# The l2 norm's inverse root: Ln and Exp on ScalarE become Sqrt on ScalarE and a reciprocal on VectorE

### What is the reference?

```python
def l2norm(t):
    return t / jnp.clip(jnp.linalg.norm(t, axis=-1, keepdims=True), 1e-12)

h = shift_token(x)
qkv = h @ wqkv                       # 1024 -> 3 * 512
q, k, v = jnp.split(qkv, 3, axis=-1)
q, k, v = (to_heads(q), to_heads(k), to_heads(v))   # 8 heads of 64
q = l2norm(q) * qs
k = l2norm(k) * ksc
q, k = rotary_xpos(q, k)
o = local_attention(q, k, v)
```

### What was edited?

In the first loop of `_qk_chain`, ScalarE's Ln becomes Sqrt, and its Exp with scale -0.5 becomes a reciprocal on VectorE over the same tile. The clip at 1e12 and everything else stay.

```diff
             p.task("scalar", lambda e, c=c, pb=pb: e.activation(
-                ROWS[:, pb, :], psq[:, pb, :], AF.Ln),
+                ROWS[:, pb, :], psq[:, pb, :], AF.Sqrt),
                 reads=(f"psq{pb}",), writes=(f"LNR{pb}",),
-                tag=f"f{l}.l2ln{m}.{c}")
-            p.task("scalar", lambda e, pb=pb: e.activation(
-                ROWS[:, pb, :], ROWS[:, pb, :], AF.Exp, scale=-0.5),
-                reads=(f"LNR{pb}",), writes=(f"LNR{pb}",), tag=f"f{l}.l2ex{m}.{c}")
+                tag=f"f{l}.l2sq{m}.{c}")
+            p.task("vector", lambda e, pb=pb: e.reciprocal(
+                ROWS[:, pb, :], ROWS[:, pb, :]),
+                reads=(f"LNR{pb}",), writes=(f"LNR{pb}",), tag=f"f{l}.l2rc{m}.{c}")
             p.task("vector", lambda e, c=c, pb=pb: e.tensor_scalar(
                 RSTDB[:, pb, c * 512:(c + 1) * 512], ROWS[:, pb, :], 1e12,
                 None, op0=ALU.min),
```

### What does the profiler show before the change?

How to read it: one execution, slowest core, us unless ns; L and a number is a source line. 1 busy time by engine, 2 the same in 40 slices (tenths; PEclk the granted TensorE clock), 3 DMA queues, 4 the chain that set the end, 5 groups by cost and what they waited for, 6 DMA issues and landing times. The chain is left out here.

```text
span 3911.6 us, 34958 instructions; the slowest of 8 cores (3896.1 to 3911.6 us)
## 1 busy us (share of the span) xinstructions
PE 2667.6 (68%) x11773; PEld 1159.6 (30%) x11952; DVE 1154.4 (30%) x2173; ACT 891.0 (23%) x1586; POOL 204.4 (5%) x262
## 2 busy tenths in 40 slices
PE   1287795895934456665698998544665567989982
PEld 1222342342411123332243343111333312433332
DVE  3512541110123444345211111234444352111113
ACT  2322011342112134451210010221344402101100
POOL 0000000000000000000011011100000001111100
PEclk8588897897966665557799999766655578999995
DMA  5200003103431000000355556100000004565467
GB/s 125 81 11 1 1 1 61 26 1 65 140 118 22 11 11 1 1 1 11 38 67 61 62 67 63 33 11 11 11 1 1 2 10 51 68 60 63 59 73 242
DMA packets 213606, 170.29 MB, mean 44 GB/s; under 512 B 97573, under 2 KB 193976, under 8 KB 208312
## 3 DMA queue, kind: packets, MB, share of 16 engines
q0 software_dynamic: 200896, 119.59, 21.6%
q1 hardware_dynamic: 12536, 48.44, 4.1%
HBM read 237.26 MB, written 25.17 MB: 67 GB/s over the span
## 5 line engine op out<-in xcount | busy, mean ns | idle before, releaser
L1215 PE MATMUL pa<-N,W1B 128*128 128x512 bf16 x1392 | 337.5, 384 | 70.6 <-DMA W1B<-w1ag 69.7
L1177 PE MATMUL px<-PROD,W2B 128*128 128x512 bf16 x1378 | 321.0, 386 | 52.1 <-DMA W2B<-w2cb 49.9
L1227 PE MATMUL pg<-N,W1B 128*128 128x512 bf16 x1364 | 330.1, 381 | 3.8 <-issue 2.5
L1239 DVE TENSOR_TENSOR PROD<-pa,GEB 128x1024 bf16<-128x1024 f32 x88 | 107.8, 1225 | 630.6 <-ACT GEB L1234 630.6
L1338 PE MATMUL pS<-KP,QP 64*128 64x512 bf16 (+2 forms) x448 | 151.2, 421 | 161.8 <-ACT PB L1367 120.4
L611 PE MATMUL psim<-KF,QT 128*128 128x512 bf16 x1004 | 223.0, 382 | 51.3 <-DVE QT L593 50.3
L893 PE MATMUL pqkv<-ABF,WQKV 128*128 128x512 bf16 x750 | 195.8, 423 | 65.9 <-DVE ESC L840 47.1
L1359 DVE TENSOR_REDUCE small<-pS 128x1 f32<-128x640 f32 (+4 forms) x256 | 182.5, 737 | 188.1 <-PE pS L1345 184.4
L1234 ACT ACTIVATE GEB<-pg,B1G 128x1024 bf16<-128x1024 f32 x88 | 98.1, 1115 | 553.3 <-PE pg L1227 553.3
L1405 PE MATMUL pPT<-ident_bf,PB 128*128 128x128 bf16 x1120 | 144.0, 311 | 97.4 <-DVE PB L1383 97.4
L1215 PEld LDWEIGHTS pa<-N,W1B 128*128 128x128 bf16 x1408 | 138.7, 99 | 239.6 <-issue 77.5
(11 more groups left out here) (139 smaller groups left out, 2907.2 us busy)
## 6 DMA issues: line engine op xcount, KB each, us to landing
W1B<-w1ag POOLq DMA_DIRECT2D x88, 512.0 KB, 5.9
W2B<-w2cb POOLq DMA_DIRECT2D x32, 704.0 KB, 7.8
XT<-x SPq DMA_DIRECT2D x16, 512.0 KB, 4.3
xn_scr<-XNW POOLq DMA_DIRECT2D x16, 512.0 KB, 3.9
WH<-W_hidden POOLq DMA_DIRECT2D x8, 1024.0 KB, 31.8
XNB<-xn_scr SPq DMA_DIRECT2D x8, 1024.0 KB, 6.5
s_scr<-SB POOLq DMA_DIRECT2D x8, 1024.0 KB, 8.4
XF<-xn_scr SPq DMA_DIRECT2D x8, 1024.0 KB, 23.4
```

Of the source, the lines that this page charges most:

```text
L1177: e.matmul(px[:, pb, :], W2B[:, s2, k, :], PROD[:, k, cc * 512:(cc + 1) * 512], start=(k == 0), stop=False)
L1215: e.matmul(pa[:, mp, cc * 512:(cc + 1) * 512], W1B[:, sl, k, 0:128], self.N2[:, k, nh0 + cc * 512:nh0 + (cc + 1) * 512], start=(k == 0), s ...
L1227: mm = e.matmul(pg2[:, mp, cc * 512:(cc + 1) * 512], W1B[:, sl, k, 128:256], self.N2[:, k, nh0 + cc * 512:nh0 + (cc + 1) * 512], start=(k ...
```

### How fast was the old version?

| | |
|---|---|
| time, median of 2 runs | 3914.84 us (3914.32 to 3915.35) |
| profiled execution, time and span | 3913.22 us, 3911.6 us |
| spans of the 8 cores | 3896.1 to 3911.6 us |
| busy over the span: TensorE, VectorE, ScalarE | 2667.6, 1154.4, 891.0 us |
| mean granted TensorE clock | 0.780 |
| ROWS<-psq (Ln), x64 | 37.4 us, 584 ns each |
| ROWS<-ROWS (Exp), x64 | 40.2 us, 629 ns each |
| RSTDB<-ROWS (minimum), x64 | 26.8 us, 418 ns each |
| VectorE idle before RSTDB<-ROWS | 238.0 us, released by ROWS (Exp) |
| 1210 to 1270 us: TensorE, VectorE, ScalarE busy | 28.66, 22.91, 13.29 us of 60, clock 0.66 |

### Faster or slower?

The kernel now needs 4.9% more time.

The changed kernel is slower: ratio of its time to that of the kernel before 1.0489, 95% interval 1.0435 to 1.0544. Its executions lie at 4094.96 to 4099.63 us, with one more at 4154.57 us, those of the kernel before at 3913.97 to 3916.74 us; the middles of the two ranges, 4097.3 and 3915.4 us, are 182 us apart, a ratio of 1.0465. (In some executions of any kernel the cores of a die run at a lower granted clock and take several per cent longer; these are left out of every comparison here, while the one of 4154.57 us, with all cores a little low at 0.755 to 0.761, is counted in the 1.0489 and makes its interval wide.)

A forecast was written before the change was run, and what follows sets the result against it. A serial chain of VectorE, TensorE and ScalarE steps, not TensorE's throughput or the weights, was taken to bound the q and k projection; 64 periods, each about 3.65 us longer, add 234 us: 3915 + 234 = 4149 us, predicted 4148, range 4055 to 4170 us.

The forecast's parts named there:

- The path: q and k part of both layers' projection stage: one serial chain sets the time, passed 64 times, all of it exposed.
- Ln to Sqrt costs nothing: On ScalarE in the chain, Sqrt in Ln's place was counted as equal at 0.59 us.
- The price of a reciprocal: VectorE, 2x512 in each chunk: estimated 8.1 ns a column, 4.3 us, against 0.63 us for Exp; period grows about 3.65 us.
- The scale of TensorE's clock: Projection stage matmuls: the clock's scale should not matter, as the matmuls there wait already; no time was added for it.
- The rival of no change: Reciprocal on VectorE runs at one column a cycle, 0.69 us; 64 x 0.06 us give 3919 us; chance 0.2.

### Why was the prediction right, and where it was too high?

**The cause.** A reciprocal on VectorE over 2x512 takes 3.341 us, 6.25 ns a column, where the Exp on ScalarE took 0.63 us, and it stands 64 times on a chain that nothing overlaps (square, sum matmul, root, clip; a passage is one chunk of tokens through it). The period of a chunk went from 3.04 to 5.76 us, and 64 x 2.72 = 174 us of the 182 us follow. With an ordinary multiplication over the same tile in the reciprocal's place, on the same engine, the kernel took 3907.1 us; with the reciprocal over half of the columns it took 3997.62 us. With the next chunk's square, sum and Ln or Sqrt started ahead of this chunk's clip in both kernels, the one with the reciprocal took 4016.76 us and the one with Exp 3846.99 us, so the change still cost 170 us.

**The path: right.** The prediction said that in the projection stages of both layers neither TensorE nor the weights but a serial chain sets the time, so that all 64 passages are exposed. The two stages grew by 181.2 us on core 2, 176.1 us of it inside the passages. Halving the reciprocal took away 1.60 us of each passage and 100 us of the time (102 by the product).

**Ln to Sqrt costs nothing: right.** Both take 584 ns, the handoff is 0.68 and 0.69 us, and each projection stage keeps its one table load of 1.28 us. The Trainium skill ("ScalarE: Activation LUTs", "Table sets: the hidden batching unit") has sqrt and exp in different sets, with cheap functions such as identity in every set. The trace agrees so far: Sqrt and the Identity evictions around it ran in each stage on a single load, and the attention behind it had its own load for Exp already before the change. Sqrt beside an Exp in one loop would be another case, which no run here has.

**The price of a reciprocal: the step that was off.** The prediction took 4.3 us, 8.1 ns a column, from the few nanoseconds by which a one-column reciprocal (164 ns) exceeds its neighbours (154 and 160 ns), in the middle of a span of 5 to 11 ns. It is 3.34 us. That one term carries nearly all of the miss: 64 x 0.96 = 61 us too much (60 by the periods, where +3.65 us was forecast and +2.72 measured). The lower end of the same estimate, 2.75 us, was 0.59 us too low. A difference of 4 to 10 ns between instructions of different kinds was too coarse to be scaled by 512: by the line through the two wide shapes (0.14 us and 6.25 ns a column) one column would take 147 ns, and the 164 ns measured on the small tile differ from that by more than the whole difference that was scaled. The measured time fell into the forecast's range of 4055 to 4170 us partly by luck, as that range was narrower than the estimate under it: 5 ns a column gave 4050 us, and 11 ns, by the same sum 5.8 us each, would have given about 4245 us. The Trainium skill ("VectorE: DVE Perf Modes", "First, the fixed hardware budget") tells of an iterative divide with a repeat count of 8. Read as eight cycles for each column, at the 0.96 GHz of the same page's "Specifications", that would be an estimate of 8.3 ns; the two shapes give 6.25 ns, six such cycles, and the measurement decides. The trace agrees in direction (a column costs several times the 1.04 ns of an ordinary f32 operation), not in that reading of the number.

**The scale of TensorE's clock: a small miss, in part open.** The prediction said that it should not matter, as the matmuls there wait already. The matmuls of the two stages were busy 7.5 us longer, at a granted clock of 0.64 and 0.63 instead of 0.69 and 0.68. Of this 2.7 us are the sum matmul of the chain itself, which took 0.58 instead of 0.38 us in 48 of 64 instances, against 35 before; a wait ahead of such a matmul does not take it off the path, and the passages grew by 176.1 us instead of 174. The other 4.8 us are projection matmuls, beside 5.1 us gained outside the passages. Most of this can't be put down to the clock. Outside the passages the two stages took 404.1 us before and 411.8 us after (medians of the eight cores), but already 410.2 us with the multiplication in the reciprocal's place, where the granted clock on core 5 was 0.70 and 0.69 against 0.69 before. The cause is open.

**The rival of no change fell.** It held that the few ns at one column are a fixed price and that the rest runs at one column a cycle. That would have been 0.69 us for 512 columns; it was 3.34 us.

The two errors, 60 us too much for the 64 reciprocals and about 7 us too little for the TensorE work, leave 53 us, against the 51 us between 4148 forecast and 4097 measured.

### What carries over to other kernels?

The VectorE reciprocal over 512 columns took eight times as long as a multiplication over the same tile (3.34 against 0.41 us), and half of the columns took about half the time (1.74 us), though only two partitions held data. A full tile of 128 partitions was not tried. Where an inverse root is needed over many columns, Ln and Exp(-0.5) on ScalarE (0.59 + 0.63 us for 512) are cheaper than Sqrt and a reciprocal (0.59 + 3.34 us), as long as both find their table loaded. Before a serial loop is priced, look at what the next iteration waits for: here starting the next chunk ahead of this chunk's clip, with tiles doubled by chunk, gave 70 us to the kernel as it was, but did not hide the reciprocal, since VectorE then worked without a gap, 4.11 us a chunk.

### What did the runs show that was not expected?

A reciprocal over 2x256 took 1.741 us and over 2x512 3.341 us: 6.25 ns a column, fixed part 0.14 us, with practically the same value in every instance (3340 to 3342 ns for 512 columns). With two chunks in flight, where VectorE had no gap, most took 3.333 us.

TensorE's mean granted clock over the projection stages fell from 0.69 and 0.68 to 0.64 and 0.63 when each passage grew from 3.04 to 5.76 us with the same matmuls in it; the matmuls' busy time rose from 306.9 to 314.4 us. The 64 sum matmuls of the chain took 0.38 or 0.58 us each: the shorter time came 29 times in the kernel before and 16 times with the reciprocal (both on core 2), and 56 times with Ln and Exp and two chunks in flight (core 5). Outside the passages the projection stages took 6 us longer with the multiplication on VectorE (410.2 us) and 8 us longer with the reciprocal (411.8 us) than with Exp on ScalarE (404.1 us, medians of the eight cores), for a reason that no run here shows.
